# The silu of z in a burst of its own, the input projection of the scan ahead of a gather, and the layer-norm squares split over two states

**Profiler page.** The page is one execution under the profiler, slowest core; times in us unless marked ns, Lnnn a source line. Parts: engine busy times, 40 slices in busy tenths (PEclk is TensorE's granted clock), DMA queues, the critical chain, the costliest instruction groups (busy, mean ns, idle before and its releaser), DMA issues. The chain is left out here.

```text
span 725.4 us, 10602 instructions; the slowest of 8 cores (721.8 to 725.4 us)
## 1 busy us (share of the span) xinstructions
PE 632.9 (87%) x3759; PEld 508.8 (70%) x3759; DVE 510.3 (70%) x786; ACT 401.3 (55%) x819; POOL 412.6 (57%) x287
## 2 busy tenths in 40 slices
PE   8997788879788978896676768699999999999998
PEld 5674465557556745664454645489999999999997
DVE  6798998899889979997989993684334243333334
ACT  2766768776876679677767656453303133123143
POOL 3199899789888987998899972672000000000000
PEclk9999999899899989998967789989999999999999
DMA  8355456545443434454546400400000000000000
GB/s 176 58 132 112 98 100 109 81 87 99 99 92 74 109 90 99 77 109 92 165 132 155 103 22 1 99 1 1 1 13 13 1 15 1 13 13 1 13 4 23
DMA packets 38692, 48.65 MB, mean 67 GB/s; under 512 B 7152, under 2 KB 37872, under 8 KB 38384
## 3 DMA queue, kind: packets, MB, share of 16 engines
q1 hardware_dynamic: 35520, 44.36, 29.2%
q10 hardware_dynamic: 3120, 3.62, 1.5%
HBM read 45.90 MB, written 2.06 MB: 66 GB/s over the span
## 5 line engine op out<-in xcount | busy, mean ns | idle before, releaser
L924 POOL TENSOR_TENSOR drive<-du,brow 128x1152 f32<-128x1152 f32 x95 | 252.4, 2657 | 9.3 <-DMA brow<-rows_dram 9.3
L1025 DVE TENSOR_TENSOR_SCAN hst<-far,carry,drive 128x384 f32<-128x384 f32 x160 | 154.9, 1000 | 11.7 <-ACT far L728 11.5
L499 PE MATMUL gather<-ident,prod 128*128 128x128 f32 x864 | 124.2, 295 | 20.9 <-ACT gather L728 20.9
L728 ACT ACTIVATE far<-delta,aneg 128x384 f32<-128x384 f32 x192 | 110.0, 582 | 51.4 <-DVE hst L1025 47.3
L499 PEld LDWEIGHTS gather<-ident,prod 128*128 128x128 f32 x864 | 111.1, 153 | 30.4 <-issue 23.5
L1410 PE MATMUL wps<-xm,weights 128*128 128x144 f32 x768 | 128.7, 291 | 1.0 <-POOL tpm L1338 1.0
L1314 POOL TENSOR_SCALAR trs<-tmv 96x3 f32<-96x3 f32 x16 | 4.3, 267 | 205.7 <-DVE tmv L1624 205.1
L899 POOL TENSOR_TENSOR prod<-hst,crow 128x384 f32<-128x384 f32 x96 | 98.9, 1030 | 38.0 <-DVE hst L1025 22.0
L1410 PEld LDWEIGHTS wps<-xm,weights 128*128 128x128 f32 x768 | 107.6, 191 | 3.8 <-POOL tpm L1338 1.7
L494 PE MATMUL cps<-low,pick_r 128*128 128x384 f32 x96 | 51.2, 533 | 49.7 <-DVE prod L1015 49.7
L1015 DVE TENSOR_TENSOR prod<-hst,cps 128x768 f32<-128x768 f32 x96 | 89.0, 927 | 5.0 <-issue 3.4
(11 more groups left out here) (225 smaller groups left out, 1169.5 us busy)
## 6 DMA issues: line engine op xcount, KB each, us to landing
brow<-rows_dram SPq DMA_DIRECT2D x96, 192.0 KB, 3.6
crow<-crows_dram SPq DMA_DIRECT2D x96, 192.0 KB, 3.6
out_dram<-x_a SPq DMA_DIRECT2D x8, 144.0 KB, 1.8
weights<-wmm_dram ACTq DMA_DIRECT2D x1, 1024.0 KB, 6.6
weights<-wkt_dram ACTq DMA_DIRECT2D x1, 1024.0 KB, 6.9
x_a<-x_dram SPq DMA_DIRECT2D x1, 936.0 KB, 9.0
out_dram<-x_b SPq DMA_DIRECT2D x8, 72.0 KB, 2.0
weights<-wmt_dram ACTq DMA_DIRECT2D x1, 512.0 KB, 6.0
```

Of the source, the lines that this page charges most:

```text
L499: return nc.tensor.matmul(gather_flat[:, bass.ts(b, P)], src[:, b % ND, bass.ts(b // ND, P)], ident[:], is_transpose=True, start=(s == 0 a ...
L728: nc.scalar.activation(decay[m], delta[:, par, m, :], ACT.Exp, scale=aneg[:, m, s:s + 1]).then_inc(decayed.sem, 1)
L924: nc.gpsimd.tensor_tensor(drive[:, t % RING], du[:], brow[:, t % RING, :].unsqueeze(1).broadcast_to([P, ND, TC]), ALU.mult).then_inc(drive ...
L1025: nc.vector.tensor_tensor_scan(hst[:, s % RING, m, :], decay[m], drive[:, s % RING, m, :], carry[:, s, m:m + 1] if n.off else 0.0, ALU.mul ...
```

**Timings so far.**

- time, median of 3: 726.17 us (725.71 to 797.62)
- profiled execution: 727.21 us, span 725.4 us on the slowest core, 721.8 us on the fastest
- busy, share of the span: PE 87%, DVE 70%, ACT 55%, POOL 57%
- one chunk of the scan: 68.5 us: PE 58.2, DVE 62.0, ACT 51.5, POOL 61.1 busy
- granted TensorE clock: 0.946 of full speed, in the chunk 0.95

**Computes.**

```python
xin, z = jnp.split(jnp.einsum('bhwc,oc->bhwo', x_hwc, in_proj_w), 2, axis=-1)
xact = _silu(conv3x3_depthwise(xin) + conv_b)            # u
xp = jnp.einsum('bld,od->blo', x_flat, x_proj_w)         # x_proj: dt_low, B, C
delta = jax.nn.softplus(dt_low @ dt_proj_w.T + dt_proj_b)
h = exp(delta * A) * h + (delta * u) * B                 # 16 states a channel
y = sum_over_states(h * C) + u * D_param
out = (y - mu) * rsqrt(var + EPS) * ln_g + ln_b          # over 384 channels
out = out * _silu(z)
fused = fuse(out_proj(out)); x = x + instance_norm(fused)
```

**Modification.** The silus of u and z were one burst in state 5; the silu of z goes to state 1 with two table loads of its own. ACT's third conv block is taken in state 4 instead of 5. The three squares of the layer-norm statistics were in state 4; the mean and one square go to state 3, two squares stay. PE issues x_proj in state 6 before `gather_up` and not behind it. In the start, POOL's first `whole_taps` waits for the conv weights of DVE, 5 warm-up matmuls stand for 3, and one table load goes behind `x_low`.

```diff
@@ tensor, emit @@
                     if S and (n.off or s >= 1):
                         spread_c(n, s, par)
+                    if A and s == 6:
+                        x_proj(n)
                     if O and s < 2:
                         gather_up(n.shift(-1), ST - 2 + s, (n, s))
...
-                    if A and s == 6:
-                        x_proj(n)
...
-            warm_up(3, hst[:, 0, 0])
+            warm_up(5, hst[:, 0, 0])
@@ scalar @@
+            def spreads(n, blocks):
+                if 0 in blocks:
+                    act.wait_ge(yt_set.sem, yt_set.after(n, f"{ND - 1}"))
+                    nc.scalar.activation(sums[:, 1, :], sums[:, 0, :], ACT.Copy, scale=-1.0 / DI).then_inc(mean_set.sem, 1)
...
+                for j in blocks:
+                    nc.scalar.activation(og[:, j, :], yt[:, j, :], ACT.Square, bias=sums[:, 1, j:j + 1],
+                                         accum_out=sums[:, 2, j:j + 1]).then_inc(spread_set.sem, 1)
...
+            def silu_u(n):
                 if on("A", n) and n.off >= 0:
                     act.wait_ge(pre_set.sem, pre_set.after(n, f"{ND - 1}"))
                     act.wait_ge(du_set.sem, du_set.after(n.shift(-1), "x"))
                     nc.scalar.activation(u[:], pre[:], ACT.Silu).then_inc(u_set.sem, 1)
+                    nc.scalar.preload_act_table_set("natural_log_exp_and_others")
+
+            def silu_z(n):
                 if on("O", n):
                     act.wait_ge(zpre_set.sem, zpre_set.after(n.shift(-1), f"{ND - 1}"))
...
                     nc.scalar.activation(sz[:], zpre[:], ACT.Silu).then_inc(sz_set.sem, 1)
-                if on("S", n) and n.off >= 0:
-                    nc.scalar.preload_act_table_set("natural_log_exp_and_others")
+                    if on("S", n):
+                        nc.scalar.preload_act_table_set("natural_log_exp_and_others")
@@ scalar, take @@
-                if A and s in (0, 3, 5):
-                    m = (0, 3, 5).index(s)
+                if O and s in (3, 4):
+                    spreads(n, (0,) if s == 3 else (1, 2))
+                if A and s in (0, 3, 4):
+                    m = (0, 3, 4).index(s)
...
                 if s == 5:
-                    silus(n)
+                    silu_u(n)
+                if s == 1:
+                    silu_z(n)
...
-                if O and s == 4:
-                    spreads(n)
...
                 if A and s == 7:
                     x_low(n, 1 - par)
+                    if early:
+                        nc.scalar.preload_act_table_set("natural_log_exp_and_others")
@@ gpsimd @@
+            pool.wait_ge(diag_set, 2)
             whole_taps(2)
```

More of the change, by code:

```diff
@@ L259, in layer0 @@
         yt_set = count("yt_set", [(f"{j}", "O", 1) for j in range(ND)])
-        mean_set, spread_set = count("mean_set", [("x", "O", 1)]), count("spread_set", [("x", "O", 1)])
+        mean_set, spread_set = count("mean_set", [("x", "O", 1)]), count("spread_set", [("x", "O", ND)])
         veps_set, rstd_set = count("veps_set", [("x", "O", 1)]), count("rstd_set", [("x", "O", 1)])
@@ L616, in take_y @@
                 nc.scalar.activation(yt_flat[:, part], gather_flat[:, part], ACT.Copy, accum_out=sums[:, 0, i:i + 1]).then_inc(yt_set.sem, 1)
[L618 to L628, removed]
+            def spreads(n, blocks):
+                if 0 in blocks:
+                    act.wait_ge(yt_set.sem, yt_set.after(n, f"{ND - 1}"))
+                    nc.scalar.activation(sums[:, 1, :], sums[:, 0, :], ACT.Copy, scale=-1.0 / DI).then_inc(mean_set.sem, 1)
+                    act.wait_ge(mean_set.sem, mean_set.after(n, "x"))
+                    if more(n, 1):
+                        act.wait_ge(filled.sem, filled.after(n.shift(-1), "out1"))
+                for j in blocks:
+                    nc.scalar.activation(og[:, j, :], yt[:, j, :], ACT.Square, bias=sums[:, 1, j:j + 1],
+                                         accum_out=sums[:, 2, j:j + 1]).then_inc(spread_set.sem, 1)
             def take_xin(n, m):
@@ L685, in silu_of_first @@
                 nc.scalar.activation(u[:, m, :], pre[:, m, :], ACT.Silu).then_inc(u_first, 1)
-                if m == FIRST_ORDER[-1]:
-                    act.wait_ge(u_first, ND)
-                    nc.scalar.preload_act_table_set("natural_log_exp_and_others")
-            def silus(n):
+            def silu_u(n):
                 if on("A", n) and n.off >= 0:
```

**Outcome.** New time over old: 1.0127, so slower.

| | before | after |
|---|---|---|
| time, median of 4 | 725.97 us | 734.76 us (734.08 to 736.73) |
| ratio | | 1.0127 (95%: 1.0102 to 1.0152) |
| profiled execution: spans of the cores | 721.8 to 725.4 us | 727.7 to 734.9 us |
| median span of the cores, die 0, die 1 | 723.5, 723.6 us | 729.4, 729.2 us |
| busy on the slowest core: PE, DVE, ACT, POOL | 632.9, 510.3, 401.3, 412.6 us | 636.7, 510.0, 412.1, 413.9 us |

The change costs about 8.8 us. Some 5.7 us of that are on the median core, and the slowest core has some 3 us more. The execution of 797.62 us among those before is left out of the ratio; in another one like it (795.76 us) cores 4 to 7 had a granted clock near 0.80 and the others near 0.945. Only ACT does much more work (+10.8 us, of which eight added table loads of 1.28 us are 10.3 us); the other engines wait more.

A forecast was written before the change was run, and what follows sets the result against it. The scan decides, with PE setting the pace in states 14 to 4; four full chunks about +2.5 us, last chunk +1, first about -1, start about -1.5 sum to +1 us: 727.2 us, between 721 and 734.

The forecast's parts named there:

- x_proj ahead saves 2.2 us a chunk: State 6: with x_proj before the gather, DVE's second wait goes and ACT no longer idles before x_low, about 2.2 us a chunk.
- The z burst pushes TensorE back by 2.1 us a chunk: State 1: the 3.7 us burst delays the decay of block 1 of state 3, pushing PE's gapless stretch back about 2.1 us.
- State 5 comes to +0.4 us, and its wait of 2.74 us is not shortened: State 5: burst loses the z silu (1.1 us), but three decays (1.6 us) precede its first load; the 2.74 us wait stays.
- A full chunk comes to +0.3 us, up to +1.3: Each full chunk: 2.1 + 0.4 - 2.2 = +0.3 us, up to +1.3 if x_proj runs at the lower clock.
- The last chunk costs +1 us: Last chunk of the scan: it has the z burst alone of these changes, giving +1 us.
- The start and the first chunk give -2.5 us: Start: about -1.5 us, DVE's first weight product no longer beside POOL's; first chunk, without the z burst: about -1 us.
- The low clock behind the new wait: PE's new state 2 wait lowers the clock; 8 conv matmuls take 2.84 us longer in each of four chunks, reaching 739 us.

**Why the prediction was wrong.**

**The main cause.** The changed kernel is 8.8 us slower mainly because the burst for the silu of z, put into state 1, makes ScalarE late with the decays: it costs 9.9 us in this kernel (with it put back beside the silu of u and all else changed the kernel took 724.86 us, against 734.76), and 6.4 us as the only change to the kernel before (732.32 against 725.9; the interval of the ratio, 1.0057 to 1.0181, is wide). The burst is 3.8 us long, two table loads of 1.28 us and a silu of 1.17 us. Behind it the decay of the second channel block for state 3 comes 2.4 us late. TensorE, which had been working without a gap, waits 1.9 us for it ahead of a gather, and VectorE waits 1.03 + 0.62 + 0.38 us; the shorter burst of state 5 gives back only about 1.05 us. Splitting one burst in two adds two loads in each of four chunks. The place counts too: in the last chunk the burst had both loads before as well, and moved from state 5 to state 1 it makes VectorE wait 1.88 us instead of 0.60. With the burst as the only change the median core lost 2.1 us in the four full chunks and 3.5 us in the last. The Trainium skill, "ScalarE: Activation LUTs", section "Table sets: the hidden batching unit", says to batch activation calls by set. The trace agrees: a load took 1.28 us, and one burst beats two by 9.9 us here, though the place of the second burst has its share in that.

**The second cause** is the third conv block, taken in state 4 instead of 5. ScalarE waits 3.11 us for a conv that TensorE ends no sooner, and holds back decays meanwhile: VectorE waits another 1.37 us. It is nearly as large: with this take alone put back the kernel took 727.16 us, 7.6 us less. With the take and the split squares as the only change it took 732.12 against 726.13, 6.0 us more. The squares weren't run by themselves, but with them split and the take put back VectorE had only the waits that the z burst makes.

**The gain** is x_proj ahead of the gather: by itself 718.96 against 725.9 us. Alone the parts come to -6.9 + 6.4 + 6.0 = +5.5 us; together they measured +8.8. The trace shows one reason: with the z burst as the only change, VectorE's wait behind x_proj shrinks from 1.89 to 0.92 us on the same core and chunk, and with the take and the squares as the only change to 1.18 us, which pays part of either. With x_proj ahead that wait is gone already and can't pay again. The changes to the start were not run by themselves.

Step by step:

- *x_proj ahead saves 2.2 us a chunk.* The mechanism was right: the wait of VectorE behind x_proj is gone on the usual core, and x_proj took 2.15 us instead of 3.84, as TensorE runs it at the high clock. The size was too large: with x_proj moved alone the four full chunks of the median core were 6.3 us shorter together, 1.6 us each.
- *The z burst pushes TensorE back by 2.1 us a chunk.* Right: 1.90 us before the gather of state 2, which came at 181.92.
- *State 5 comes to +0.4 us, and its wait of 2.74 us is not shortened.* Right in size, 1.37 + 1.70 = 3.07 us of waits against 2.74, but not in the place: the wait for the burst did shrink, to 1.70 us, and the 1.37 us are a new wait for the three decays behind the early take.
- *A full chunk comes to +0.3 us, up to +1.3.* On the median core the four intervals between the updates of delta grew from 67.91, 68.23, 68.25 and 67.70 us to 68.64, 68.78, 68.79 and 69.73 us, +3.9 us in all, where +2.5 was predicted. The gain and the two costs nearly cancel, so an error of 0.4 us in one of them is an error of 2 us in the sum.
- *The last chunk costs +1 us.* Mis-sized: from the last update of delta to the gate the median core took 94.61 us instead of 92.58, +2.0, and with the z burst as the only change 96.09, +3.5. There is no x_proj there to set against the late decays, and hardly a wait in state 5 to shorten.
- *The start and the first chunk give -2.5 us.* Mis-sized: the first update of delta came 0.9 us earlier (80.80 against 81.73). VectorE's first weight product did fall, from 3.17 to 1.36 us on core 4, and the first conv started at 11.48 us instead of 13.09. But the first chunk pays for the early take as well: its two long waits on core 0, 1.92 and 1.38 us, became 1.41 and 1.88 us, so the first chunk gained nothing. With the take alone put back the first update on core 0 came at 78.96 us, against 80.70 in the changed kernel and 81.95 before, so the term that was missing is the early take in the first chunk.
- *The low clock behind the new wait* was named as the way to a clearly slower kernel, priced at 2.84 us in each of four chunks of a core, and then put at nothing in the sum and left out of the range. **This step failed.** It doesn't come in every chunk: 1.7 us (4.53 against 2.84) for one group, in three of the profiled execution's 8 x 4 chunks. But the time is that of the slowest of eight cores, so one core that meets it can set it. With the wait filled by nine copies of a small matmul no group was slow, the usual core stayed at 729 us, and the kernel took 732.09 us, 2.7 us less. That would have been inside the range of 721 to 734, but still 5 us above the forecast.

So the prediction found the waits and summed them for one usual core, and two things failed. The sum of that core was mis-sized, +1.0 us against +5.7: some 1.4 us too little in the four full chunks, 1 us in the last and 1.6 us in the start and the first chunk, with some 0.7 us that these spans don't hold. And it had nothing for the spread of the cores, which cost 3 us more. Either alone would have left the time inside the range.

**What to carry to other kernels.**

Where one engine works without a gap, look for what a late result puts in front of it, however idle the engine looks that causes it: ScalarE was busy 55% of the time here, and TensorE lost 1.9 us a chunk to it. What such a wait costs depends on the waits behind it: alone, the z burst took back almost all of its waits in one full chunk and hardly any in the last. An in-order engine should not take a result a slot early if its producer ends no sooner, because all behind the take waits too. And of a bundle of reorderings each part should be timed alone: here one part gained 6.9 us by itself and two others lost 6.4 and 6.0 us.

**What was not expected of the hardware.**

A TensorE wait of 1.9 us was at times followed by the clock of 1.2 GHz and at times not, with the same instructions around it: 4.53 us and 2.84 us for the same eight matmuls, with a granted clock of 0.79 and 1.00 over the 8 us around them. It was rare (3 of 32 chunks of the profiled execution), and yet each of the four executions of the changed kernel had a core at a mean clock of 0.937, which was the slowest of the eight, and none with the wait filled went below 0.941.
